# A chain of six layers: row 0's later shares by transfer, centred rows from TensorE, more gated places, another order

## The diff under test

The shares of row 0 from expert 6 on no longer come from TensorE but through memory, like those of the other rows; the selector has 6 experts instead of 15. The gated values have ten places in place of six. For the rows of the second four-bit layer (c of 2 and 3) TensorE makes the attention's output a second time with centred weights, so that the rows come without their mean: the maximum and the division read this bank, ScalarE's squares of it give the variance, and the statistics and the centring are left out. The centred weights are made once in VectorE. The order of all engines' lists is new; a part of TensorE's and ScalarE's is shown.

```diff
-SEL_PART = 5
+SEL_PART = 3
...
+    def dve_centre_out(self, dve):
+
+        env = self.env
+        dve.wait_ge(self.wo1_in, 16)
+        dve.tensor_reduce(self.om[:, :], env.wo1[:, :], AX.X, ALU.add).then_inc(self.out_step, 1)
+        dve.wait_ge(self.out_step, 1)
+        dve.scalar_tensor_tensor(env.wo1c[:, :], self.om[:, :].to_broadcast([P, P]), -1.0 / P, env.wo1[:, :],
+                                 ALU.mult, ALU.add).then_inc(self.out_step, 1)
+        dve.wait_ge(self.out_step, 2)
+        dve.wait_ge(self.ready, 1)
+        dve.tensor_scalar(env.wo1wc[:, :], env.wo1c[:, :], self.lnwb[:, 0:1], None, ALU.mult)\
+            .then_inc(self.out_centred, 1)
...
-    GATES, GATED, ACTS = 4, 6, 4
+    GATES, GATED, ACTS = 4, 10, 4
     CHUNK = 5
     CHUNKS = E // CHUNK
     WHOLE = {0: 5}
     ROUTED = 8
+
+    SPREAD = 6
...
+    def spread_of(self, c, k):
+
+        return (max(self.CHUNK * k, self.SPREAD) if c == 0 else self.CHUNK * k), self.CHUNK * (k + 1)
+
+    def spread_in(self, c, k):
+
+        return 16 * (c + (1 if self.CHUNK * (k + 1) > self.SPREAD else 0))
+
     def sp_weights_in(self, sp, c, k):
 
-        a, b = self.CHUNK * k, self.CHUNK * (k + 1)
-        if k == 0:
-            sp.wait_ge(self.combT_out, 16 * c)
-        if c > 1:
+        a, b = self.spread_of(c, k)
+        if b <= a:
+            return
+        sp.wait_ge(self.combT_out, 16 * (c + 1))
+        if c > 1 or (c == 1 and b > self.SPREAD):
             sp.wait_ge(self.a_done, E * (c - 1) + b)
-        sp.dma_start(self.WS[:, a:b, :], self.spread[c, a:b, :].unsqueeze(0).to_broadcast([P, self.CHUNK, CN]))\
+        sp.dma_start(self.WS[:, a:b, :], self.spread[c, a:b, :].unsqueeze(0).to_broadcast([P, b - a, CN]))\
             .then_inc(self.ws_in[k], 16)
...
-        pe.wait_ge(self.load.sel_done, min(e + 1, E - 1) // SEL_PART + 1)
+        pe.wait_ge(self.load.sel_done, (e + 1) // SEL_PART + 1)
         wait(pe, self.a_done, e)
-        for k in range(min(2, E - e)):
+        for k in range(2):
             ins = pe.matmul(self.w_bank[:, k * CN:(k + 1) * CN], self.env.sel[:, e + k, :],
...
-        if c == 0:
+        if c == 0 and e < self.SPREAD:
             dve.wait_ge(self.w_ready, e // 2 + 1)
             weight = self.w_bank[:, e % 2 * CN:(e % 2 + 1) * CN]
         else:
-            dve.wait_ge(self.ws_in[e // self.CHUNK], 16 * c)
+            dve.wait_ge(self.ws_in[e // self.CHUNK], self.spread_in(c, e // self.CHUNK))
             weight = self.WS[:, e, :]
...
+        if c >= 2:
+            dve.wait_ge(self.by_act[r], self.BY_ACT + self.CENTRED)
+            dve.tensor_scalar(self.ve[:, r, :], self.sq[:, r, :], 36.0 * LN_EPS, None, ALU.add)\
+                .then_inc(self.by_dve[r], 3)
+            return
         if c == 0:
...
+    def act_var(self, act, c):
+
+        r = c % 2
+        act.wait_ge(self.diff.by_pe[r], self.diff.CENTRED)
+        for j in range(CT):
+            ins = act.activation(self.xc[r][:, j, :], self.centred(c)[:, j, :], ACT.Square, scale=6.0 / math.sqrt(P),
+                                 accum_out=self.sq[:, r, j:j + 1])
+        ins.then_inc(self.by_act[c % 2], 1)
+
+    def centred(self, c):
+
+        if c < 2:
+            return self.xc[c % 2]
+        return self.diff.centred(c % 2).rearrange("p (t d) -> p t d", t=CT)
+
     def dve_x_absmax(self, dve, c):
...
-        self.QX[c % 2].dve_absmax(dve, self.blocks(self.xc[c % 2]))
+        self.QX[c % 2].dve_absmax(dve, self.blocks(self.centred(c)))
...
-        self.QX[r].dve_round(dve, k, ALU.add)
+        self.QX[r].dve_round(dve, k, ALU.subtract if k else ALU.add)
...
+    def centred(self, c):
+        return self.q_banks[c][1][:, 0:CN]
+
+    def pe_old_centred(self, pe, c):
+
+        pe.wait_ge(self.by_act[c], self.XT)
+        pe.wait_ge(self.by_dve[c], self.MULTIPLIED[1])
+        pe.wait_ge(self.load.out_centred, 1)
+        for t in range(CT):
+            cols = slice(t * P, (t + 1) * P)
+            pe.matmul(self.centred(c)[:, cols], self.xt[:, c, cols], self.env.centre[:, :], start=(t == 0), stop=False)
+            ins = pe.matmul(self.centred(c)[:, cols], self.env.lnb[:, :], self.env.wo1c[:, :], start=False, stop=False)
+        ins.then_inc(self.old_centred[c], 1)
+
+    def pe_out_centred(self, pe, c):
+        pe.wait_ge(self.by_act[c], self.AT)
+        for t in range(CT):
+            cols = slice(t * P, (t + 1) * P)
+            ins = pe.matmul(self.centred(c)[:, cols], self.xt[:, c, cols], self.env.wo1wc[:, :], start=False,
+                            stop=(t == CT - 1))
+        ins.then_inc(self.by_pe[c], 1)
 
...
-        self.pe_keep(pe, 7, 15)
+        self.pe_keep(pe, 7, 27)
         moe.pe_turn_x(pe, 0)
-        self.pe_keep(pe, 7, 2)
+        self.pe_keep(pe, 7, 3)
         moe.pe_gate_up(pe, 0, 0)
+        moe.pe_logits(pe, 0)
         moe.pe_gate_up(pe, 0, 1)
-        moe.pe_logits(pe, 0)
         moe.pe_gate_up(pe, 0, 2)
         self.pe_keep(pe, 7, 2)
         moe.pe_down(pe, 0, 0)
+        moe.pe_down(pe, 0, 1)
         moe.pe_gate_up(pe, 0, 3)
+        self.pe_keep(pe, 7, 6)
+        moe.pe_turn_comb(pe, 0)
         moe.pe_gate_up(pe, 0, 4)
-        moe.pe_down(pe, 0, 1)
+        moe.pe_weights(pe, 0)
+        moe.pe_turn_x(pe, 1)
+        moe.pe_down(pe, 0, 2)
         moe.pe_gate_up(pe, 0, 5)
-        self.pe_keep(pe, 7, 11)
-        moe.pe_turn_comb(pe, 0)
         moe.pe_gate_up(pe, 0, 6)
-        self.pe_keep(pe, 7, 5)
-        moe.pe_turn_x(pe, 1)
-        moe.pe_weights(pe, 0)
-        moe.pe_down(pe, 0, 2)
+        moe.pe_weights(pe, 2)
+        moe.pe_logits(pe, 1)
         moe.pe_down(pe, 0, 3)
         moe.pe_gate_up(pe, 0, 7)
         moe.pe_gate_up(pe, 0, 8)
+        moe.pe_weights(pe, 4)
         load.pe_centre(pe, 0)
-        moe.pe_weights(pe, 2)
+        moe.pe_down(pe, 0, 4)
+        moe.pe_down(pe, 0, 5)
...
-        ret.pe_turn_z(pe, 0)
+        self.pe_keep(pe, 4, 1)
         moe.pe_down(pe, 1, 13)
-        ret.pe_out(pe, 0)
+        self.pe_keep(pe, 4, 1)
+        moe.pe_turn_x(pe, 2)
         moe.pe_down(pe, 1, 14)
         moe.pe_down(pe, 1, 15)
         moe.pe_down(pe, 1, 16)
-        self.pe_keep(pe, 4, 4)
+        moe.pe_logits(pe, 2)
+        moe.pe_gate_up(pe, 2, 0)
         moe.pe_turn_y(pe, 1)
-        moe.pe_turn_x(pe, 2)
+        moe.pe_gate_up(pe, 2, 1)
         ret.pe_turn(pe, 1)
-        moe.pe_logits(pe, 2)
+        moe.pe_gate_up(pe, 2, 2)
+        moe.pe_turn_comb(pe, 2)
         ret.pe_values(pe, 1)
         ret.pe_project(pe, 1, 0)
         ret.pe_project(pe, 1, 1)
-        moe.pe_turn_comb(pe, 2)
-        moe.pe_gate_up(pe, 2, 0)
-        moe.pe_gate_up(pe, 2, 1)
+        moe.pe_gate_up(pe, 2, 3)
+        moe.pe_gate_up(pe, 2, 4)
+        moe.pe_down(pe, 2, 0)
         ret.pe_state(pe, 1)
         ret.pe_turn_qk(pe, 1)
-        moe.pe_gate_up(pe, 2, 2)
-        moe.pe_down(pe, 2, 0)
-        ret.pe_score(pe, 1, 0)
         moe.pe_down(pe, 2, 1)
-        moe.pe_gate_up(pe, 2, 3)
-        moe.pe_gate_up(pe, 2, 4)
-        ret.pe_score(pe, 1, 1)
         moe.pe_gate_up(pe, 2, 5)
         moe.pe_gate_up(pe, 2, 6)
+        ret.pe_score(pe, 1, 0)
+        moe.pe_gate_up(pe, 2, 7)
+        moe.pe_gate_up(pe, 2, 8)
+        ret.pe_score(pe, 1, 1)
         moe.pe_down(pe, 2, 2)
...
+        diff.pe_old_centred(pe, 1)
+        diff.pe_old_centred(pe, 0)
+        self.pe_keep(pe, 4, 2)
         diff.pe_values_sum(pe, 0, 0)
         diff.pe_values_sum(pe, 0, 1)
-        diff.pe_old(pe, 1)
-        self.pe_keep(pe, 4, 5)
+        self.pe_keep(pe, 4, 1)
         diff.pe_values_sum(pe, 1, 0)
+        diff.pe_values_sum(pe, 1, 1)
         diff.pe_turn_a(pe, 0)
-        diff.pe_values_sum(pe, 1, 1)
-        diff.pe_out(pe, 0)
-        self.pe_keep(pe, 4, 9)
+        self.pe_keep(pe, 4, 2)
+        diff.pe_out_centred(pe, 0)
+        self.pe_keep(pe, 4, 2)
         diff.pe_turn_a(pe, 1)
         self.pe_keep(pe, 4, 2)
-        diff.pe_out(pe, 1)
-        self.pe_keep(pe, 4, 7)
+        diff.pe_out_centred(pe, 1)
+        diff.pe_old(pe, 0)
+        diff.pe_old(pe, 1)
+        diff.pe_out(pe, 0)
+        self.pe_keep(pe, 4, 1)
         fp4.pe_turn_x(pe, 2)
         self.pe_keep(pe, 4, 2)
         fp4.pe_gate(pe, 2, 0)
+        fp4.pe_old(pe, 2)
         fp4.pe_up(pe, 2, 0)
-        fp4.pe_old(pe, 2)
-        self.pe_keep(pe, 4, 3)
+        diff.pe_out(pe, 1)
+        fp4.pe_turn_x(pe, 3)
         fp4.pe_gate(pe, 2, 1)
         fp4.pe_up(pe, 2, 1)
...
+        diff.act_root(act, 1)
+        fp4.act_var(act, 2)
+        diff.act_at(act, 1)
+        fp4.act_var(act, 3)
+        fp4.act_x_square(act, 2)
         diff.act_add(act, 0)
-        diff.act_root(act, 1)
-        fp4.act_centre(act, 2)
-        diff.act_at(act, 1)
-        fp4.act_x_square(act, 2)
+        fp4.act_xt(act, 2)
+        fp4.act_x_square(act, 3)
+        fp4.act_silu(act, 2, 0)
...
         self.load.sp_load(sp)
+        self.moe.sp_weights_out(sp, 0)
         self.fp4w.sp_load(sp)
```

(143 more changed lines are left out.)

414 lines of the change are left out of this document (181 added, 233 removed).

## The program it belongs to

```
x = x + 0.5 * experts(norm(x))        # 15 experts, top 3 of each token, and a shared one
x = x + retention(norm(x))            # 8 heads, decay mask, group norm, gate
x = x + 0.5 * experts(norm(x))        # same weights
x = x + 0.5 * four_bit_ffn(norm(x))   # blockwise FP4 of inputs, weights and hidden values
x = x + differential_attention(norm(x))
x = x + 0.5 * four_bit_ffn(norm(x))   # same weights

experts:      a = gelu(g) * xh * mult ; y = sum over e of comb[t, e] * (a_e @ fc2_e.T + fc2_b_e) + shared
four_bit_ffn: xn = xb / scale, scale = max|xb| / 6 over 16 values, q = nearest of {0,.5,1,1.5,2,3,4,6} * scale
              fp4(silu(fp4(x) @ fp4(w_gate).T) * (fp4(x) @ fp4(w_up).T)) @ fp4(w_down).T
attention:    a = (softmax1 - lam * softmax2) @ v, over the 8 heads of a token (q, k rotated) ; rms norm ; @ Wo
```

## Baseline

| What | Value |
| --- | --- |
| Time, median of 3 runs | 214.47 us (213.16 to 230.93) |
| The profiled execution | 214.67 us |
| Its span, slowest core (core 2) | 212.9 us |
| Spans of the cores | 207.5 to 212.9 us |
| Busy share of the span: TensorE, VectorE, ScalarE, GpSimd | 93%, 72%, 48%, 17% |
| Filler products on TensorE (line 1612) | 134, busy 35.5 us |
| Chain that ended last: TensorE, VectorE, ScalarE, transfers, issue | 64%, 14%, 8%, 5%, 5% |

### Its profile

How to read it: one execution, slowest core, us unless ns; L and a number is a source line. 1 busy time by engine, 2 the same in 40 slices (tenths; PEclk the granted TensorE clock), 3 DMA queues, 4 the chain that set the end, 5 groups by cost and what they waited for, 6 DMA issues and landing times.

```text
span 212.9 us, 3434 instructions; the slowest of 8 cores (207.5 to 212.9 us)
## 1 busy us (share of the span) xinstructions
PE 198.2 (93%) x1166; PEld 146.1 (69%) x1166; DVE 153.7 (72%) x437; ACT 102.3 (48%) x220; POOL 36.0 (17%) x38
## 2 busy tenths in 40 slices
PE   7999999999999879968999799998989999989984
PEld 2675787897787457744988697963457998844453
DVE  2395677759687576526489889959996898478990
ACT  5797353753944039511543964443339114346333
POOL 1546115003304425000321120001001100010000
PEclk9999999999999999995899999999999999999999
DMA  5999300049100000391000065000000000000001
GB/s 131 238 307 317 106 0 0 7 90 207 73 5 0 0 0 6 73 220 76 3 2 2 0 183 193 0 2 0 3 0 0 0 3 0 0 0 6 0 0 49
DMA packets 5416, 12.25 MB, mean 58 GB/s; under 512 B 588, under 2 KB 2583, under 8 KB 5399
## 3 DMA queue, kind: packets, MB, share of 16 engines
q1 hardware_dynamic: 5255, 11.93, 20.4%
q10 hardware_dynamic: 144, 0.11, 0.3%
HBM read 11.72 MB, written 0.31 MB: 57 GB/s over the span
## 4 chain that ended last, share of the span: by engine, by line
PE 64%; DVE 14%; ACT 8%; DMA 5%; issue 5%; POOL 3%; DVEq 0%; ACTq 0%
PE bank L632 11%; PE bank L79 7%; PE bank L1450 7%; PE bank L80 6%; PE bank L81 6%; PE bank L1612 5%; DMA moe_weights<-spread_weights 4%; PE bank L1329 3%; DMA spread_weights<-moe_comb_turned 2%; PE bank L573 2%; PE bank L872 2%; POOL ret_y_rstd L909 1%; PE bank L561 1%; PE bank L1303 1%; PE bank L846 1%
## 5 line engine op out<-in xcount | busy, mean ns | idle before, releaser
L581 ACT ACTIVATE moe_gelu<-bank,small 128x256 f32<-128x256 f32 x68 | 31.5, 475 | 31.8 <-PE bank L81 31.3
L79 PE MATMUL bank<-moe_xh,fc1h 128*128 128x256 f32 x126 | 40.1, 318 | 0.3 <-POOL fc1l L245 0.3
L632 PE MATMUL bank<-moe_act,fc 128*128 128x256 f32 x136 | 36.0, 390 | 2.5 <-DVE moe_act L607 2.2
L594 DVE SCALAR_TENSOR_TENSOR moe_gated<-bank,small,moe_gelu 128x256 f32<-128x256 f32 x60 | 28.3, 480 | 13.0 <-ACT moe_gelu L581 12.8
L1612 PE MATMUL bank<-ones 128*128 128x512 bf16 x134 | 35.5, 406 | 1.1 <-DVE moe_chosen L416 1.1
L80 PE MATMUL bank<-moe_xh,fc1l 128*128 128x256 f32 x126 | 36.1, 286 | 0.0
L81 PE MATMUL bank<-moe_xl,fc1h 128*128 128x256 f32 x126 | 36.0, 286 | 0.0
L632 PEld LDWEIGHTS bank<-moe_act,fc 128*128 128x128 f32 x136 | 23.3, 189 | 8.4 <-DVE moe_act L607 4.6
L79 PEld LDWEIGHTS bank<-moe_xh,fc1h 128*128 128x128 f32 x126 | 24.4, 193 | 4.4 <-issue 2.5
L607 DVE SCALAR_TENSOR_TENSOR moe_act<-moe_weights,small,moe_gated 128x256 f32<-128x256 f32 x45 | 21.1, 501 | 6.3 <-DMA moe_weights<-spread_weights 4.4
L80 PEld LDWEIGHTS bank<-moe_xh,fc1l 128*128 128x128 f32 x126 | 24.5, 195 | 0.3
(11 more groups left out here) (232 smaller groups left out, 314.2 us busy)
## 6 DMA issues: line engine op xcount, KB each, us to landing
moe_weights<-spread_weights SPq DMA_DIRECT2D x9, 640.0 KB, 8.5
load_fc<-in_fc1T SPq DMA_DIRECT2D x3, 384.0 KB, 9.0
fc<-in_fc2T SPq DMA_DIRECT2D x3, 256.0 KB, 7.6
load_fc<-in_fc1T SPq DMA_DIRECT2D x2, 256.0 KB, 4.7
load_fc<-in_fc1T SPq DMA_DIRECT2D x1, 512.0 KB, 8.5
ret_rope<-in_rope SPq DMA_DIRECT2D x1, 512.0 KB, 9.7
ret_attn_w<-in_attnW SPq DMA_DIRECT2D x1, 384.0 KB, 10.2
fp4w_gate_up<-in_wgu SPq DMA_DIRECT2D x1, 384.0 KB, 9.4
```

The lines of the kernel that those rows point to most:

```text
L79: pe.matmul(out, w_hi, x_hi, start=start, stop=False)
L581: act.activation(self.GS[:, g % self.GATES, :], self.gx_banks[g % 3][:, 0:CN], ACT.Gelu, bias=self.env.b1[:, i, 1:2]).then_inc(self.gelu_d ...
L594: dve.scalar_tensor_tensor(out, self.gx_banks[g % 3][:, CN:], self.env.b1[:, i, 0:1], self.GS[:, g % self.GATES, :], ALU.add, ALU.mult).th ...
L632: pe.matmul(y, env.fc2[:, i * P:(i + 1) * P], self.A[:, g % self.ACTS, :], start=(i == 0), stop=(i == SLOTS - 1)).then_inc(self.y_step, 1)
```

## A guess before measuring

Expert stage: TensorE, nearly always busy except at row 2; later layers: VectorE and step dependences. 4 + 1 + 1.5 + 1 + 1.5 - 1 - 1 = 7 us less than 213.5, so about 206.5 us, range 201 to 211.5.

## Measured

The kernel now needs 3.7% less time.

The changed kernel takes 205.75 us (205.43 to 206.21), the kernel before 213.65 us beside it (214.06 us over all its executions): ratio 0.9627, 95% interval 0.9583 to 0.9671.

The account below looks back on a forecast made before the run.

Parts of the forecast that it names:

- faster by over 2%: Whole kernel: the outcome given chance 0.77, against 0.19 for within 2% and 0.04 for slower by over 2%.
- The head of row 2: Expert stage: row 2's turn and logits ahead of row 1's last shares, nine projections behind; 4 us plus 1 us gained.
- the 5.5 us: TensorE at row 2, 90 to 100 us: 2.57 us idle plus about 2.9 us of slow clock; 4 counted as gain.
- The 1 us forecast before 80 us: TensorE between 70 and 80 us: 1 of the 2.0 us idle there counted as gain.
- Row 0's share products: Row 0 of the experts: products fall from 15 to 6, worth 2.5 us, of which 1.5 counted.
- Centred rows: Second four-bit layer: addition, statistics and centring leave the 5.7 us between addition and turn; 1 us saved.
- 1 us lost on VectorE for centring the weights: VectorE's new centring of the output weights: a loss of about 1 us.
- Earlier first four-bit layer: First four-bit layer started earlier, inside row 3 of the experts: may give 1.5 us.
- Twelve more fillers at the head: Head of the kernel: twelve added fillers cost 1 us.

## Review

### Why the prediction was right, and which of its steps were not

The prediction of 206.5 us (201 to 211.5) and of "faster by over 2%" held: 205.75 us, ratio 0.9627, 7.9 us less than before where 7 were forecast. Its terms held much less well. In each pair of cores 0/1, 2/3, 4/5 and 6/7 one core ends some 3 us after the other, so the numbers below are given for the earlier core of each pair, in the mean, and for the slowest core of all.

**The main cause.** It is the rearrangement of the expert and retention rows as a whole, with row 0's later shares moved from TensorE to a transfer. With this part alone on the kernel before, the earlier core of each pair took 203.2 us, against 207.7 before and 200.2 with the whole change: 4.5 of 7.5 us. At the slowest core it is 4.4 of 7.9 us (211.8, 207.4 and 203.9 us). The profiled executions split this further. They give, for the mean of the earlier cores, the end of the first four-bit layer (row 1's addition) and the time from there to the end of the span, in us:

| Kernel | First four-bit layer ends | From there to the end |
| --- | --- | --- |
| before | 158.2 | 49.6 |
| whole change | 152.4 | 48.0 |
| expert and retention rows' part alone | 152.2 | 51.4 |
| the same, lambda's exponential late as before | 153.4 | 49.7 |
| whole change, row 2's head late | 154.8 | 48.0 |
| whole change, row 0's shares by TensorE | 156.6 | 48.0 |
| whole change, first four-bit layer late | 152.4 | 49.5 |
| whole change, statistics and tail lists as before | 151.9 | 50.6 |
| whole change, centred rows undone, lists kept | 152.2 | 52.8 |
| before, with the early head alone | 162.3 | 49.6 |

So the part gains 6.0 us in its own stretch, as much as the whole change does there (5.8), and gives 1.8 back behind it. There the function table for the exponentials was loaded in 1.28 us right ahead of the attention's exponentials, on the chain that ended last; with the exponential of lambda late as before, the later stretch took 49.7 us again.

TensorE's timeline of core 5, up to the end of row 3's last down product, tells what went, in us. A product counts until it ends or the next one starts; idle time holds the 1.1 us ahead of the first:

| Kernel | End | Fillers | Idle | Share products | All else |
| --- | --- | --- | --- | --- | --- |
| before | 136.0 | 12.8 | 6.4 | 3.2 | 113.7 |
| this part alone | 130.5 | 12.4 | 4.5 | 1.3 | 112.3 |
| whole change | 131.9 | 12.2 | 4.3 | 1.3 | 114.1 |

Of 5.6 us, 1.9 are nine share products less, 1.9 idle time, 0.4 fillers, and 1.4 lie in the time of the other products, whose cause stays open. The whole change has 2.4 us of four-bit products in that stretch as well. How much the order and how much the ten places gave wasn't separated.

**The head of row 2, its turn and logits ahead of row 1's last products (forecast: 4 of the 5.5 us of idle time and low clock at 90 to 100 us, and 1 more before).** This is the step whose reason failed. Putting the head back late in the changed kernel did cost 3.7 us (209.49 us), so the size looked right. But the 5.5 us were read on the slowest core, and the earlier cores had no such hole. Between 90 and 100 us TensorE of core 2 was busy 7.43 us at clock 0.79. Core 5 in the same execution (us, busy us and instructions of TensorE, its weight loads, VectorE, ScalarE and GpSimd, clock, transfer share, GB/s):

```profile
80.00:90.00 10.00, 9.65 (x60) 7.20 (x60) 6.37 (x24) 7.64 (x17) 3.10 (x5) 1.00 0.28 94
90.00:100.00 10.00, 10.00 (x79) 7.67 (x80) 7.00 (x16) 4.17 (x9) 0.67 (x1) 1.00 0.40 105
```

The earlier cores 1, 3 and 6 were busy 10.00 us at clock 1.00 there too; they had a low clock 10 us sooner, 0.85 to 0.89, yet core 5, which never had it, ended with them (207.5 to 208.0 us). Still the earlier cores gained 7.5 us, the whole of it. And the time by which the later cores end behind the earlier ones, the part that the 5.5 us stood for, did not go: 3.2 us before, 3.1 us after. In the changed kernel it arises one row earlier, and on three of the four later cores the clock is 0.83 there, at 50 to 60 us. What the early head saves on the earlier cores is 2.9 us of order, at full clock. The 1 us forecast before 80 us was on firmer ground: TensorE was busy 8.0 of the 10 us from 70 us on in all eight cores, and 9.24 to 9.56 after. Nor is the early head a part that stands by itself: made alone on the kernel before it gave 218.68 us, 5.0 more than before, since the retention's addition came no sooner (75.2 us) and TensorE waited 2.1 us for the turned row's input.

**Row 0's share products (forecast 1.5 us).** Mechanism right, size low. Nine products less are 1.9 us on TensorE's timeline (3.2 to 1.3 us), and the transfer alone in the old lists gave the earlier cores 1.9 us (207.7 to 205.8) but the slowest core only 1.0. In the new lists the products cost more than their time: put back there, the kernel took 211.39 us, 3.3 us more on the earlier cores and 5.7 us on the slowest. Where the rest comes from was not isolated.

**Centred rows (forecast 1 us gained, 1 us lost on VectorE for centring the weights).** Net nothing was forecast, and this is the largest miss. From the output product's end to the turn 5.7 us became 4.9, near the forecast, but with statistics and the lists from the value sums on as before the kernel took 208.56 us, 2.8 more, and all of it lies behind the first four-bit layer. The three operations that centre the weights on VectorE took 0.27, 0.30 and 0.29 us, so 1 us was about their size, in a stretch where they held nothing up: the first four-bit layer ends at 152.4 us with them and at 151.9 to 152.2 without, and the difference is there before they run. What the centred rows give beyond those 0.8 us seems to come with the order, which can put row 3's maximum before row 2's rounding; that is argued. With the new lists kept and the centring undone, the kernel took 210.95 us, with TensorE of core 1 busy 5.41 of 10 us and then at clock 0.71. How the 2.8 us divide between the centring and the order was not separated. The load of the exponentials' function table, 1.28 us, is no part of them: in the run with statistics and lists as before it is on no core's chain.

**Earlier first four-bit layer (forecast 1.5 us).** Put back late, it cost 1.1 us at the slowest core and 1.2 us on the earlier ones, but not in that layer. On the earlier cores it ends at 152.4 us with the early start and without: the layer is 1.0 us shorter, and row 3's addition comes 1.0 us later. The cost of undoing it comes behind the layer, where 48.0 us became 49.5.

**Twelve more fillers at the head (forecast a loss of 1 us).** The first turn does start later, at 8.3 to 9.9 us over the cores, behind 27 fillers, against 6.4 to 7.3 us before. Yet filler time up to row 3's end is 12.2 us against 12.8 on core 5, and idle time 4.3 against 6.4. No net loss shows.

So the sum came near in part by luck. By stage it fits: 5.5 us were forecast for the expert and retention rows (4 + 1 + 1.5 - 1) and 1.5 for what follows (1 + 1.5 - 1), and the earlier cores gained 5.8 up to the end of the first four-bit layer and 1.6 behind it. But 4 of the 5.5 were credited to a hole that the earlier cores never had. And centring was put at net nothing, where undoing it together with its lists costs 2.8 us.

Putting back the four parts one at a time costs 3.7, 5.6, 1.5 and 2.8 us at the medians, 13.6 in all, where the change gained 7.9. Lists laid out by hand fit together, and each undone part also leaves the others misfit.

### What to carry to other kernels

Before a stall on the slowest core is booked as gain, look at the same stretch on the other cores: what only every second core has may just move to the next place where the two meet. Price a reordering by what each step finds to do while it waits, since the same move can be worth 3 us in one list and cost 5 in another. And when one term of a new order is undone to measure it, the lists around it have to be refitted, or the run measures the misfit.

### What the runs showed of the hardware

**The cores of a pair part in a transfer, once.** One core of each pair 0/1, 2/3, 4/5, 6/7 ended about 3 us after the other in all kernels (2.7 to 4.9 us in the mean). Times of a core are counted from its own first instruction; the traces don't show whether the two cores of a pair start at the same instant. By these clocks the cores 0 and 1 of the kernel before issue row 2's three loads 1.3 us apart. The transfer view of core 0, 78 to 96 us in 40 slices:

```profile
GB/s 0 0 0 0 0 0 0 0 0 0 0 0 0 68 0 0 2 0 0 0 0 0 0 0 68 250 171 216 205 273 0 216 421 319 421 421 421 432 421 114
...
moe_weights<-spread_weights SPq DMA_DIRECT2D x3, 640.0 KB, 7.7
spread_weights<-moe_comb_turned SPq DMA_DIRECT2D x1, 15.0 KB, 3.4
```

and of core 1 in the same execution:

```profile
moe_weights<-spread_weights SPq DMA_DIRECT2D x3, 640.0 KB, 6.7
spread_weights<-moe_comb_turned SPq DMA_DIRECT2D x1, 15.0 KB, 1.4
```

The 15 KB store took 3.4 us on the one and 1.4 us on the other, and core 0 held 420 GB/s only from about 92.4 us on. By its own clock core 1's loads were ending then. The cores of a pair come out of one such transfer about 3 us apart and stay so: in the changed kernel the stores of row 1 start at 40.36 us on core 1 and 40.53 on core 0, and those of row 2 at 77.80 and 80.88 us, taking 1.4 us on both. That the two transfers hinder each other fits this, but is argued. The page "Trainium Architecture — The Big Picture" of the Trainium skill, section "The hierarchy (trn2)", says that two cores share one HBM stack, core 0 with 1, 2 with 3 and so on; the pairs seen here are these. That the shared stack is what slows the transfer was not tested.

**A small exponential had warmed the table.** Before, the exponential of two values for lambda, right ahead of the attention, carried the 1.28 us table load while ScalarE was off the chain; moved far ahead, the load came back in front of the attention's own exponentials. With the old attention lists it is on the chain there, and the time behind the first four-bit layer grew from 49.7 to 51.4 us. In the changed kernel the load stands in the same place (157.26 us on core 3), but the chain runs through TensorE's products at that time, and the load is not on it. The page "ScalarE: Activation LUTs" of the Trainium skill, section "What ACT_TABLE_LOAD costs", gives about 1283 ns for a load; by that the trace agrees, with 1.28 us.
